# One wd half queued first on ScalarE, and the third adapter product from split operands

### Which function is being tuned?

```python
w = weight[adapter_ids]                          # one 512x512 matrix per sequence
y = jnp.einsum('bsi,boi->bso', x, w)             # adapter product, A
w_deq = _dequant(ffn_weight, scale_inv)          # 128x128 blocks, each times its scale
x = x + jnp.einsum('bsi,oi->bso', y, w_deq) + bias   # first F stage
# then a second layer: a LoRA product, a dense product C and a mixture of low-rank experts
```

### What does the change do?

The first half of `wd` is issued by ScalarE, second in its queue, ahead of every weight of SyncE; the second half follows the four chunks of products 0 and 1. Two products are direct instead of three; product 2 is split like those behind it, after the first part of F. ScalarE and VectorE do the first `wd` half ahead of the results of products 0 and 1. The first matmul of zeros for bank 2 is replaced by one into bank 7.

```diff
-    DIRECT = 3
+    DIRECT = 2
...
-    stream = chunks_of(*(("w0", b) for b in range(DIRECT - 1)))
-    for c in range(CHUNKS):
-        stream += [("w0", DIRECT - 1, c), ("wd", 0, c)]
+    stream = [("wd", 0, 0)] + chunks_of(*(("w0", b) for b in range(DIRECT))) + [("wd", 0, 1)]
...
             adapters = list(read_adapters(0, EARLY))
-            for n in range(len(stream)):
+            for n in range(1, len(stream)):
...
             act.dma_start(x1[:, 0, :, :], xT[0]).then_inc(x_in[0], 16)
+            first = chunk_no["wd", 0, 0]
+            act.dma_start(staged[first][:, :], wd[:, 0:CCOLS]).then_inc(stage_in[first], 16)
             act.dma_start(scale_sb[:, :, :], wd_scale.partition_broadcast(P)).then_inc(small_in["scale"], 16)
...
# ScalarE
+            split_wd(0)
+            split_wd(1)
             split_y(0)
             split_y(1)
-            split_wd(0)
-            split_wd(1)
             split_wd(2)
             split_wd(3)
+            split_x(2)
+            split_weight("w0", 2, 0)
+            split_weight("w0", 2, 1)
             split_x(3)
             split_weight("w0", 3, 0)
+            copy_y(2)
             split_weight("w0", 3, 1)
+            split_x(4)
             split_y(2)
-            split_x(4)
             split_weight("w0", 4, 0)
             split_weight("w0", 4, 1)
             copy_y(3)
...
# VectorE
-            split_y(0)
-            split_y(1)
             scale_wd(0)
             scale_wd(1)
             split_wd(0)
             split_wd(1)
+            split_y(0)
+            split_y(1)
             scale_wd(2)
             scale_wd(3)
             split_wd(2)
             split_wd(3)
+            split_x(2)
+            split_weight("w0", 2, 0)
+            split_weight("w0", 2, 1)
             split_x(3)
             split_weight("w0", 3, 0)
             split_weight("w0", 3, 1)
+            split_x(4)
             split_y(2)
-            split_x(4)
             split_weight("w0", 4, 0)
...
# TensorE
             pe.wait_ge(zeros_ready, 1)
+            nc.tensor.matmul(bank[7][:, :], zeros[:, 0:P], zeros[:, :], start=True, stop=True)
             for b in range(DIRECT):
                 nc.tensor.matmul(bank[b][:, :], zeros[:, 0:P], zeros[:, :], start=True, stop=False)
...
             stage_f0_first()
             stage_a(DIRECT, 0)
             stage_a(DIRECT, 1)
+            stage_a_and_turn(DIRECT + 1)
             stage_a_and_turn(HB)
             stage_f0_second(lambda: turn_y(HB))
```

More of the change, by code:

```diff
@@ L79, in adaln_ffn_program @@
     chunk_no = {key: n for n, key in enumerate(stream)}
-    assert DIRECT * CHUNKS + CHUNKS == STAGES
     def is_direct(key):
```

### What did one profiled run look like?

The page is one execution under the profiler, slowest core; times in us unless marked ns, Lnnn a source line. Parts: engine busy times, 40 slices in busy tenths (PEclk is TensorE's granted clock), DMA queues, the critical chain, the costliest instruction groups (busy, mean ns, idle before and its releaser), DMA issues.

```text
span 150.5 us, 2174 instructions
## 1 busy us (share of the span) xinstructions
PE 145.3 (97%) x752; PEld 121.2 (81%) x752; DVE 102.1 (68%) x174; ACT 72.4 (48%) x133; POOL 26.1 (17%) x40
## 2 busy tenths in 40 slices
PE   5999999999999999999999999999999999999992
PEld 2299999889898888788897888778888888888892
DVE  1001699779997992799999777659999991013251
ACT  2001469596888953846377953373385940000000
POOL 2000002262150000000000000000049956800000
PEclk9999999999999999999999999999999999999999
DMA  3899999999988200000000000000009999999763
GB/s 73 263 316 417 410 407 403 395 392 364 357 323 258 101 4 0 0 0 0 0 0 0 4 0 0 0 0 0 4 0 122 134 134 143 174 183 224 201 246 121
DMA packets 12508, 23.24 MB, mean 154 GB/s; under 512 B 1616, under 2 KB 5968, under 8 KB 12496
## 3 DMA queue, kind: packets, MB, share of 16 engines
q1 hardware_dynamic: 6048, 17.57, 31.5%
q0 software_dynamic: 5872, 5.25, 23.5%
q10 hardware_dynamic: 576, 0.27, 0.9%
HBM read 16.79 MB, written 2.10 MB: 126 GB/s over the span
## 4 chain that ended last, share of the span: by engine, by line
PE 87%; DMA 6%; SPq 4%; issue 1%; DVE 0%; DVEq 0%
PE bank L980 27%; PE bank L981 26%; PE bank L982 26%; DMA staged<-w 6%; PE bank L1087 3%; SPq L328 2%; PE bank L1028 1%; PE bank L1012 1%; PE bank L1101 1%; SPq L333 1%; PE bank L1159 1%; SPq L323 0%; PE bank L1172 0%; SPq L341 0%; DVE staged L853 0%
## 5 line engine op out<-in xcount | busy, mean ns | idle before, releaser
L384 POOL DMA_DIRECT2D staged<-x x8 | 10.5, 2975 | 66.0 <-DVE staged L783 66.0
L980 PE MATMUL bank<-y_hi,wd_hi 128*128 128x256 f32 (+1 forms) x64 | 21.9, 341 | 0.0
L982 PE MATMUL bank<-y_hi,wd_lo 128*128 128x256 f32 (+1 forms) x64 | 21.5, 336 | 0.0
L981 PE MATMUL bank<-y_lo,wd_hi 128*128 128x256 f32 (+1 forms) x64 | 21.5, 336 | 0.0
L853 DVE TENSOR_TENSOR staged<-bank,staged 128x512 f32<-128x512 f32 (+1 forms) x9 | 5.5, 630 | 18.1 <-DMA staged<-staged 15.3
L644 DVE TENSOR_TENSOR y_lo<-bank,y_hi 128x512 fp32r<-128x512 f32 x8 | 5.5, 687 | 17.3 <-ACT y_hi L438 17.3
L980 PEld LDWEIGHTS bank<-y_hi,wd_hi 128*128 128x128 f32 x64 | 12.1, 189 | 1.9 <-DVE y_lo L644 0.7
L1012 PEld LDWEIGHTS bank<-x,staged 128*128 128x128 f32 x96 | 10.9, 192 | 2.8 <-issue 2.8
L982 PEld LDWEIGHTS bank<-y_hi,wd_lo 128*128 128x128 f32 x64 | 12.1, 189 | 1.3
L981 PEld LDWEIGHTS bank<-y_lo,wd_hi 128*128 128x128 f32 x64 | 12.1, 190 | 1.2
L980 PE MATMUL bank<-x1s_hi,w_hi 128*128 128x512 f32 x32 | 12.6, 393 | 0.0
(11 more groups left out here) (134 smaller groups left out, 354.0 us busy)
## 6 DMA issues: line engine op xcount, KB each, us to landing
staged<-w SPq DMA_DIRECT2D x18, 512.0 KB, 9.7
staged<-x POOLq DMA_DIRECT2D x8, 256.0 KB, 9.5
staged<-staged POOLq DMA_DIRECT2D x8, 256.0 KB, 10.8
x<-xT SPq DMA_DIRECT2D x7, 256.0 KB, 8.2
out<-staged SPq DMA_DIRECT2D x7, 256.0 KB, 2.2
staged<-wd SPq DMA_DIRECT2D x2, 512.0 KB, 9.8
staged<-worg SPq DMA_DIRECT2D x2, 512.0 KB, 9.1
staged<-down SPq DMA_DIRECT2D x2, 512.0 KB, 9.0
```

The lines of the kernel that those rows point to most:

```text
L384: pool.dma_start(by_batch(total[h][m]), half_x1(h, m), accum_op=ALU.add).then_inc(added[h][m], 16)
L980: nc.tensor.matmul(acc, s_hi, m_hi, start=first, stop=False)
L981: nc.tensor.matmul(acc, s_hi, m_lo, start=False, stop=False)
L982: return nc.tensor.matmul(acc, s_lo, m_hi, start=False, stop=last)
```

### What were the times without the change?

| | before |
|---|---|
| median of 3 runs | 152.19 us (152.02 to 152.32) |
| the profiled execution's own time | 152.18 us |
| its span in the profile | 150.5 us |
| TensorE busy | 145.3 us, 97% |
| VectorE busy | 102.1 us, 68% |
| ScalarE busy | 72.4 us, 48% |

### What was expected?

TensorE was taken as the bound, busy 97% of the span: 1.3 us lost by F and product 2, plus two waits of 1.0 us, made 3.3 us, taken as 2.9: 155.1 us, 8 in 10 between 153.2 and 156.6 us.

### What happened to the run time?

Run time went up by 2.3%.

| | before | changed |
|---|---|---|
| median | 152.19 us (152.02 to 153.15, 6 runs) | 156.81 us (155.49 to 158.65, 6 runs) |
| ratio, with its 95% interval | 1 | 1.0227 [1.0198, 1.0256] |
| the profiled execution's own time | 152.18 us | 155.74 us |
| its span | 150.5 us | 154.0 us |

The change makes the kernel slower by 2.3%, about 3.5 us. Three of its six executions ran at a mean granted TensorE clock of 0.987 to 0.989 and took 157.87 to 158.65 us; they are in the median, but not in the ratio.

What follows compares the result with a forecast made beforehand.

Steps and rivals of the forecast that it cites:

- The split product costs less than the direct one: On TensorE, a direct product of 3.81 us goes, twelve matmuls (2.8 us) and turning (0.44 us) come: 0.6 us saved.
- Result 1's split would stand open, 1.4 us: In front of F, TensorE idles 1.4 us until VectorE ends splitting product 1's result; F starts near 17.2 us.
- The early wd half would delay products 0 and 1 by 0.4 us: At the start, the first wd half goes ahead of the weights and delays products 0 and 1 by an estimated 0.4 us.
- Two waits behind product 2, 1.0 us each: TensorE idles 1.0 us behind ScalarE's copy, rounding and VectorE's rest, then 1.0 us behind VectorE's work for product 4.
- taking 0.4 us off the sum: At the total: of 3.3 us summed loss, 2.9 us were taken, as parts may overlap.

### Why was the prediction right, but for one subtraction, the size of two waits and the clock?

The main cause is that the third direct product had been filling a wait: with it moved behind F, TensorE idles while result 1 is split, and the order of the other engines behind it opens two more waits. (F is the first F stage. Its first part takes the split results of products 0 and 1; its second part, for the second pair of sequences, comes behind product 4.) In numbers: the profiled span went from 150.5 to 154.0 us. With F freed from the wait for result 1 (the split read product 0's result in its place, and product 1's was left out) it was 152.5 us (1.5 less), with the order of the splits changed instead the stretch from F to its second part was 1.84 us shorter, and with both it was 150.5 us again, as before the change.

- **The split product costs less than the direct one.** Forecast: 3.81 us out, 3.2 us in. Between starts a direct product took 3.71 us (two of them 7.42 us, from product 0 to F, where both sorts of wait were taken away), the split one 3.2 us (2.75 us for its matmuls, from 22.93 to 25.68 us in the changed kernel, and 0.44 us for its turning). So it held, with 0.5 us saved and not 0.6. Nothing of it reached the end: with both sorts of wait taken away F started 3.74 us earlier than before, and the stretch behind it was 3.73 us longer, a last wait of 0.33 us in it.
- **Result 1's split would stand open, 1.4 us.** It did: 1.41 us of idle in front of F, waited for on VectorE. F started at 17.07 us; 17.2 was forecast.
- **The early wd half would delay products 0 and 1 by 0.4 us.** Product 0 began 0.59 us later (7.99 against 7.40), result 1's split 0.23 us later. The early load alone, with three direct products, took 151.97 to 152.43 us at the full clock. The Trainium skill's page "DMA: Bandwidth & Descriptors", section "Issuing engines are not separate DMA queues", says that transfers started by different engines run on the same DMA engines and interleave; the later start of product 0 agrees.
- **Two waits behind product 2, 1.0 us each.** They came, 1.2 and 0.7 us in the view of waits; another order of the splits took out 1.84 us. The view counts from the end of the last matmul, which overlaps the next one when nothing waits. Between starts they cost 2.4 us together: the stretch from F to its second part grew by 5.59 us, and product 2 is 3.2 us of that. So the forecast's 2.0 us were 0.4 us short. The view named ScalarE's copy for the second, but VectorE's rest of the weight half set it, as forecast: with the order changed, product 4 started 0.08 us after that copy had begun.
- **The step that failed: taking 0.4 us off the sum "as parts may overlap".** The sum was 3.3 us, the measured loss 3.5 us: F 2.09 us earlier, then 3.2 us for product 2 and 2.4 us for the two waits. The waits did not overlap: taken away one sort at a time they gave 1.5 and 1.84 us, together 3.5 us. With the 0.4 us taken off, 2.9 us were forecast.
- **What was missing: the clock.** The forecast counted the later weights as 0.4 us, and did not ask what TensorE's longer idle time in front of product 0 does (1.85 us against 0.30). In three of the six executions of the changed kernel the mean granted clock was 0.987 to 0.989, and the time about 2.5 us longer. This is why the median, 156.81 us, lies above the range up to 156.6, while the times at the full clock, 155.5 to 155.7 us, lie within it. None of the three was profiled, so how much of their 2.5 us is the clock and how much are weights that landed later is not shown.

### What carries over to other kernels?

Before moving a piece of work away, look at what its neighbours wait for while it runs: the saving is its own length less every wait that it covered. On the engine that bounds the kernel, add all waits and do not discount them. When a change makes that engine wait longer before its first heavy work, look at the granted clock of each execution, not only at the profiled one.

### What did the runs show of the hardware?

- TensorE's clock fell behind a longer idle stretch, in some executions of one and the same program. In the kernel whose F does not wait for result 1, one profiled execution idled 2.26 us in front of product 0, and then the granted clock was 0.50, the level of 1.2 GHz, from 9 to 12 us; another idled 1.64 us and kept 1.00, the level of 2.4 GHz. From product 0 to F it took 8.76 us in the first and 7.49 us in the second, so the half clock cost 1.27 us there. The Trainium skill's page "TensorE: Matmul & The Clock Gate", section "Part 1: The HAM clock gate (the "warmup" mystery)", says that the lower of the two levels is the default and that activity lifts it; the fall behind idle time, and the rise once the products were running, agree.
- That the longer idle time is the cause is likely, not shown. Over all kernels with the early wd half and as many matmuls of zeros as the changed kernel, 14 of 32 executions had a mean granted clock under 0.99; with one more matmul of zeros, where TensorE idled 0.62 us, none of 4; in the kernel before, where it idled 0.30 us, 1 of the 28 executions that ran beside the experiments. Four executions without a fall are few. And in the kernel with the other order of the splits, whose work up to product 0 is that of the changed kernel, none of 4 fell: in its profile the last matmuls of zeros ran slower and ended at 7.09 us, not at 6.14, so the idle time itself differs between executions.
- A long time alone does not show a fall of the clock: four more of those 28 executions of the kernel before took 154.50 to 154.69 us at a mean granted clock of 0.998 or 1.0. What made them long is open.
- The weights for product 0 land at scattered times: it began at 7.99 to 8.63 us in the seven profiles with the early wd half, and the end followed F's start. The span less F's start is 131.3 us in both kernels where F's second part comes 12 us behind it, 135.1 us in both where it comes 15.7 us behind, and 136.9 to 137.0 us in the four profiles where it comes 17.5 us behind or a little more: a shift in front of F reaches the end whole.
